# Graph network sums on one core: the dense weight matrix stored with destinations innermost

## The edit

A piece of the dense matrix holds, for one partition, 224 destinations x 8 values of the low source bits. Before, the word of destination `over` and low bits `low` lies at 8 x `over` + `low`, and a product's moving operand takes every eighth word. After, it lies at 224 x `low` + `over`, and the moving operand is 224 words in a row. Nothing else differs.

```diff
                             step(dve.tensor_scalar(low, raw_src, LOW - 1, None, ALU.bitwise_and))
-                            step(dve.scalar_tensor_tensor(low, over, float(LOW), low, ALU.mult, ALU.add))
+                            step(dve.scalar_tensor_tensor(low, low, float(WIDE), over, ALU.mult, ALU.add))
                             step(dve.tensor_tensor(line, line, low, ALU.add))
...
                 pe.wait_ge(piece_loaded[b % SLOTS], u * (16 * LOADS) + 16 * (b // SLOTS + 1))
-                piece = pieces[0:Q, b % SLOTS, :].rearrange("p (n l) -> p l n", l=LOW)
+                piece = pieces[0:Q, b % SLOTS, :].rearrange("p (l n) -> p l n", l=LOW)
                 for l in range(LOW):
                     half = 64 * (l % 2)
                     last = pe.matmul(banks[4][half:half + D, 0:WIDE], h_sb[:, b * LOW + l, :], piece[:, l, :],
```

## The computation

```python
def _spmm(edge_weight, edge_src, edge_dst, x):          # layer 2 does this twice
    msgs = edge_weight[:, None] * x[edge_src]
    return segment_sum(msgs, edge_dst, num_segments=N_NODES)
h = maximum(_layernorm(x), 0);  x = x + relu(segment_sum(w[:, None] * (h @ W)[src], dst) + b)
h = maximum(_layernorm(x), 0);  x = x + segment_sum(h[src] * w[:, None], dst)
h = maximum(_layernorm(x), 0);  x = x + _spmm(w, src, dst, _spmm(w, src, dst, h))
h = maximum(_layernorm(x), 0);  x = x + (1 + eps) * h + segment_sum(relu(h[src] + edge_attr), dst)
```

## Baseline

| quantity | before |
|---|---|
| time, median of two runs | 15596.17 us |
| the profiled execution: its span | 15537.9 us |
| TensorE matmul busy | 8050.8 us (52%) |
| weight load busy | 4696.0 us (30%) |
| GpSimd busy | 10892.9 us (70%) |
| products with the dense matrix (L708) | 32256 records, 6655.0 us busy, 583 ns mean from start to end |
| products with the selection (L572) | 15936 records, 1480.5 us busy, 266 ns mean from start to end |
| loads of dense pieces | 2016 of 784.0 KB |
| device memory read, written | 1901.01 MB, 420.11 MB |

### One profiled run, no edit

One profiled execution on the slowest core, in us unless ns is written; L12 is line 12 of the kernel. 1 busy time (PEld: TensorE's weight loads), 2 busy tenths in 40 slices (PEclk: granted clock), 3 DMA queues, 4 the chain that ended last, 5 costly groups with the idle time before them and its releaser, 6 DMA issues. The chain is left out here.

```text
span 15537.9 us, 155669 instructions
## 1 busy us (share of the span) xinstructions
PE 8050.8 (52%) x48972; PEld 4696.0 (30%) x48972; DVE 2540.0 (16%) x10021; ACT 617.1 (4%) x3422; POOL 10892.9 (70%) x10045
## 2 busy tenths in 40 slices
PE   1100000333447989999899998999921111111112
PEld 1100000111113555555455554555521111111111
DVE  4200000000001121111211112111122222222222
ACT  0000000000000000000000000000000000000000
POOL 5777888788887646666566666666667777777776
PEclk5555555666678989999999999999955555555555
DMA  7999222544557869888788898999811111111111
GB/s 235 313 289 269 0 0 0 102 87 87 100 103 184 245 185 252 245 245 244 200 248 245 244 245 208 241 243 250 245 39 38 38 39 38 38 38 39 38 38 39
DMA packets 901978, 2322.55 MB, mean 149 GB/s; under 512 B 465937, under 2 KB 645244, under 8 KB 872246
## 3 DMA queue, kind: packets, MB, share of 16 engines
q1 hardware_dynamic: 351541, 2121.99, 47.3%
q0 software_dynamic: 549888, 197.51, 11.4%
q10 hardware_dynamic: 496, 2.43, 0.1%
HBM read 1901.01 MB, written 420.11 MB: 149 GB/s over the span
## 5 line engine op out<-in xcount | busy, mean ns | idle before, releaser
L546 POOL DMA_INDIRECT rows<-h_rows,src_idx x7968 | 7637.7, 959 | 3611.5 <-issue 3504.2
L708 PE MATMUL bank<-arena,h_sb 112*48 112x224 f32 x32256 | 6655.0, 583 | 3250.1 <-DMA arena<-dense 2123.4
L708 PEld LDWEIGHTS bank<-arena,h_sb 112*48 112x48 f32 x32256 | 3253.8, 141 | 6246.4 <-issue 4026.8
L838 POOL DMA_INDIRECT dense<-place_w_now,place_now x2048 | 3189.6, 1557 | 749.4 <-issue 612.2
L572 PE MATMUL bank<-select,rows 128*48 128x64 f32 x15936 | 1480.5, 266 | 4121.2 <-DVE acc L585 2432.1
L572 PEld LDWEIGHTS bank<-select,rows 128*48 128x48 f32 x15936 | 1383.6, 161 | 4474.4 <-issue 4233.7
L557 DVE TENSOR_SCALAR select<-iota_now,dst_w 128x64 f32<-128x64 f32 x7968 | 1740.2, 313 | 123.5 <-issue 88.7
L585 DVE TENSOR_TENSOR acc<-acc,bank 48x64 f32 x996 | 213.2, 214 | 4591.8 <-PE bank L572 3781.4
L638 DVE TENSOR_TENSOR rows<-rows,arena 128x384 f32<-128x384 f32 x404 | 227.8, 564 | 2793.4 <-DMA rows<-h_rows,src_idx 2768.5
L527 ACT ACTIVATE src_idx<-edge_ends 128x8 int32 (+1 forms) x996 | 200.8, 202 | 10683.9 <-DVE select L557 5610.7
L850 DVE TENSOR_SCALAR place_now<-place 128x32 int32 (+1 forms) x64 | 13.0, 203 | 3724.7 <-DMA dense<-place_w_now,place_now 3724.7
(11 more groups left out here) (86 smaller groups left out, 356.6 us busy)
## 6 DMA issues: line engine op xcount, KB each, us to landing
arena<-dense SPq DMA_DIRECT2D x2016, 784.0 KB
dense<-arena SPq DMA_DIRECT2D x252, 1568.0 KB, 10.8
rows<-h_rows,src_idx POOLq DMA_INDIRECT x7968
arena<-edge_attr SPq DMA_DIRECT2D x402, 192.0 KB, 2.4
dense<-place_w_now,place_now POOLq DMA_INDIRECT x2048, 3.0
h_rows<-h_sb SPq DMA_DIRECT2D x10, 1176.0 KB
x_sb<-x ACTq DMA_DIRECT2D x1, 2016.0 KB
out<-x_sb SPq DMA_DIRECT2D x2, 1008.0 KB
```

The lines of the kernel that those rows point to most:

```text
L546: pool.indirect_dma_start(rows[:, r, j, :], None, h_dram[:, :], bass.IndirectOffsetOnAxis(ap=src_idx[:, r, j:j + 1], axis=0),).then_inc(ga ...
L708: last = pe.matmul(banks[4][half:half + D, 0:WIDE], h_sb[:, b * LOW + l, :], piece[:, l, :], start=(b == 0 and l < 2), stop=(b == PIECES - ...
L838: pool.indirect_dma_start(dense[g][:, :], bass.IndirectOffsetOnAxis(ap=place_now[:, k, m, q:q + 1], axis=0), place_w_now[:, k, m, q:q + 1] ...
```

## Timing with the edit

Change in run time: -3.6%.

| quantity | before | after |
|---|---|---|
| time, median of two runs | 15596.17 us | 14974.72 us (14872.31 and 15077.13) |
| ratio after / before | | 0.9638, 95% interval 0.9541 to 0.9735 |
| span of the profiled execution | 15537.9 us | 15075.3 us |

The kernel became 3.6% faster; the forecast was no change. From the page of the changed kernel: the engines' busy time and records, then the dense products and the scatter (busy and mean ns of one, then idle time before it and its releaser).

What follows compares the result with a forecast made beforehand. TensorE was taken to set the pace in the dense stages. 28,224 records x 224 columns x 0.004 ns gave 25 us, so no change was forecast: 15,550 us, within 15,360 to 15,640.

Steps and rivals of the forecast that it cites:

- the comparison: Dense products: strided read at 0.900 ns a column against contiguous selection products at 0.896, so 25 us in all.
- The rival: Dense products held by weight loads: a column falls to 0.83 ns, 443 us in all, about 15,150 us; chance 0.15.
- strongest way to slower: Dense products: contiguous reads meet writes of incoming pieces more often, 0.015 us a record, 423 us, 16,020 us; slower 0.03.
- The forecast's bound: Dense stages: TensorE sets the pace, so a faster moving-operand read shortens the path until the loads become the limit.
- The row on which I had leaned for the pace: Between 9700 and 11100 us the load queue waited 1176.2 us for TensorE to free a slot.
- The first 18 blocks: First 18 dense blocks of the build: they wait for the scatter and could give nothing.

Runs made afterwards that it cites:

- run 4174: Not a run's label but a time: in every later run the sum without a dense part took 4174 to 4180 us.

## Afterwards

### Why the prediction was wrong

**The main cause of the gain** is the read of the moving operand in the dense products. With the read alone put back to every eighth word, and the new order kept in memory, the kernel took 15536.84 us, 0.9987 of the time before (0.9964 to 1.0010). A record of 224 columns fell from 0.198 to 0.091 us, start to start on average.

**The step that failed** was the comparison. I took the selection products as the pace of a contiguous read: 64 contiguous columns at 0.896 ns each, the strided ones 0.900, so the stride costs next to nothing, 25 us in all (which gives 15,571 us; the forecast of 15,550 lies a little under its own sum). But the two averages count different things. Neighbouring dense products write alternate halves of the bank's partitions and run two at a time: in the kernel before, two records start within 0.013 us of each other and the next two 0.40 us later. Selection products all write the lower half and start one at a time, 0.056 us apart. So one strided record took 0.40 us, 1.80 ns a column; a contiguous dense record takes 0.19 us, 0.85 ns, and a selection record 0.87 ns. The stride doubled a product's time, running two at a time halved the average, and the match of 0.900 and 0.896 was a coincidence of these two factors.

The runs that show this: when the contiguous dense products were regrouped so that four in a row wrote the same half, records started alone, 0.19 us apart, until the other half had work, and the average went from 0.091 to 0.144 us; with the strided read regrouped they started alone 0.40 us apart. With 64 columns, dense records in alternate halves took 0.052 us on average where selection records at the same clock took 0.106. The Trainium skill, TensorE: Matmul & The Clock Gate, Part 3, says that outputs at different partition offsets let small products run concurrently; the record starts agree, two contiguous records within 0.007 us. Products of the same half also add into the same words of the bank; no run tells whether that or the half of the array keeps them apart.

**The rival was named for a wrong reason and mis-sized.** It had short products held by their weight loads, and a contiguous column at 0.83 ns, half of what the selection products take at the lower clock. That is nearly the pace of one contiguous product (0.85), but two run at a time: 0.42 ns a column (0.189 us for two records of 224). The weight-load reason is out too: a record's time goes with its columns, 0.87 ns each at 64 and 0.85 at 224. The forecast's strongest way to slower, 0.015 us on each record from writes of incoming pieces, came from no row; the records became shorter.

**What the stride costs** is a step. On average over alternate halves a contiguous record took 0.091 us, with every second word 0.095, every fourth 0.194, every eighth 0.198. The Trainium skill, SBUF - State Buffer, Specifications, asks for at least two hits on a 16-byte line for full bandwidth; these paces agree. Its other sentence, under Door 1, that four fp32 of stride are free, does not hold here: that is the 0.194. I had no row of the kernel before that varied the distance. But the starts of its records, two at a time and 0.40 us apart, could have told that a strided column cost twice a contiguous one.

**Why 3008 us less of products bring only 463 us of span.** The forecast's bound, "until the loads become the limit", is what happened. The three dense sums fell by 599 us and then waited for pieces: in 1400 us of the third sum TensorE's wait for loads went from 3.8 to 491.8 us. With only 64 of 224 columns multiplied the kernel took 15317.17 us, no faster; with records 58% longer on average, four products in a row to one half, the sums took 1% more. The row on which I had leaned for the pace, the load queue waiting 1176.2 us for TensorE, did not bear it: after the change it reads 1149.3 us, with TensorE waiting. The wait of TensorE alone told it.

**The first 18 blocks** I put down as worth nothing; they cost. The scatter of the build took 226 us longer beside the loads, with its waits for its own transfers up from 124.4 to 358.9 us. The eight runs fall into two groups. Where every fourth or eighth word was read, in either order of the halves, the first ten loads of a block were asked for in about 29 us and the waits came to between 108.9 and 178.9 us. Where the read was contiguous or of every second word, with 64 columns and with the halves in fours too, they were asked for in 13 to 15 us and the waits came to between 358.9 and 448.8 us. Faster products free the slots sooner, the loads queue up without TensorE's pacing, and the scatter's small transfers land late. That the queue of loads is what delays them is argued from this pattern and the trace; no run held the loads back.

**Not the change:** the sum without a dense part was 41 us shorter. With every eighth word read again it took 4174.9 us, and every later run 4174 to 4180, so the profiled execution of before was the odd one there.

### What to carry to other kernels

Judge a strided operand against a contiguous one of the same form: same place in the array, same order of neighbours. Two average paces that agree may hide two factors that cancel, here a stride that doubled each product and two products at a time; look at the starts of single records, or vary one factor, before trusting the match. Keep at least two columns' words of TensorE's moving operand next to each other (every second fp32 word was nearly free, every fourth cost double), and expect the loads, and whatever shares the DMA engines with them, to take up most of what is won.

### What the runs showed of the hardware that was not expected

- A moving operand of fp32 words 16 or 32 bytes apart cost 0.194 and 0.198 us for 224 columns, 8 bytes 0.095 and contiguous 0.091, on average in alternate halves of the bank.
- Records of 224 columns in different halves of the bank ran side by side, each with a pace of 0.19 us contiguous and 0.40 us with every eighth word, the same pace as alone. Alternating the halves one by one instead of in fours was worth 0.053 us a record on average with the contiguous read (0.144 to 0.091), where TensorE waited between pieces, and 0.014 us with every eighth word (0.212 to 0.198), where it hardly did.
- The granted clock averaged 0.54 in a dense stretch where TensorE was busy 139.22 of 300 us, and 0.97 where it was busy 200.44; the 64-column run was thus mostly at the lower level.
- With the loads as the limit their rate differed between sums of one execution: 290, 284 and 242 GB/s in 1000 us of each with every second word. What sets it stays open, and times of load-bound kernels spread accordingly (14872.31 and 15077.13 us for the changed kernel).
